# Token differences of k, v and q on VectorE instead of GpSimd, with one wide subtraction in the real part and new step orders

## The diff under test

GpSimd's difference goes, and with it GpSimd's steps "v" and "q". VectorE gets two steps per half and layer, `diff_kv` and `diff_q`. For q the operands are swapped, so that its difference has the opposite sign; the last product's real part is then a sum of pairs, done as one subtraction of twice the width and one addition, where there were two subtractions and one addition of single width. The five ORDER strings are new (cut here).

```diff
-    "dve": {"a": {"stats1", "ang_kv", "ang_q", "prep_stats", "route0", "hart", "proj",
+    "dve": {"a": {"stats1", "diff_kv", "ang_kv", "diff_q", "ang_q", "prep_stats", "route0", "hart", "proj",
...
-    "pool": {"a": {"stats1", "v", "q", "prep_stats", "stats2"}, "t": {"statsB", "q", "k", "rope"}},
+    "pool": {"a": {"stats1", "prep_stats", "stats2"}, "t": {"statsB", "q", "k", "rope"}},
...
-                if name in ("q", "v"):
-                    which = "q" if name == "q" else "kv"
-                    c = comps[n][:, ANGLES[which][0], :, :]
-                    at, end = max(h * HT, 1), (h + 1) * HT
-                    for k in range(h + 1):
-                        a_ended(pool, n, k, (which, l))
-                    nc.gpsimd.tensor_tensor(c[:, :, 1, at:end], c[:, :, 0, at:end], c[:, :, 0, at - 1:end - 1],
-                                            ALU.subtract).then_inc(diffed[n][h], 1)
...
+            def difference(n, h, l, name):
+
+                c = comps[n][:, ANGLES[name][0], :, :]
+                at, end = max(h * HT, 1), (h + 1) * HT
+                for k in range(h + 1):
+                    a_ended(dve, n, k, (name, l))
+                now, before = c[:, :, 0, at:end], c[:, :, 0, at - 1:end - 1]
+                V_.tensor_tensor(c[:, :, 1, at:end], *((before, now) if name == "q" else (now, before)), ALU.subtract).then_inc(diffed[n][h], 1)
...
                 if k == 14:
-                    tt(15, e[:, 0, :], w[:, 0, :], w[:, 1, :], ALU.subtract)
-                    tt(16, e[:, 1, :], w[:, 2, :], w[:, 3, :], ALU.add)
-                    tt(17, z[no][:, m], e[:, 0, :], e[:, 1, :], ALU.subtract)
+                    tt(15, e, w[:, 0:2, :], w[:, 2:4, :], ALU.subtract)
+                    tt(16, z[no][:, m], e[:, 0, :], e[:, 1, :], ALU.add)
...
+                if name in ("diff_kv", "diff_q"):
+                    difference(n, h, l, name[5:])
```

More of the change, by code:

```diff
@@ L73, in stream_a @@
     for l in range(L):
-        names = ["stats1", "norm1", "ln1_T", "kv", "k", "v", "turn_kv", "q", "ang_kv", "cos_kv", "turn_q",
+        names = ["stats1", "norm1", "ln1_T", "kv", "k", "v", "diff_kv", "turn_kv", "q", "ang_kv", "cos_kv", "turn_q", "diff_q",
                  "ham0", "ang_q", "cos_q", "ham1"]
@@ L170 @@
 ORDER = {
[L171 to L189, removed]
@@ L190 @@
-    "pool": "ababbadcabdcdadcbcabbadabccdcbdacdabbabcdcacdcbdababacabbdadtcdtttdtctdttttdctcttttttttttttttttttttttttt"
-           "tttttttttttttt",
-    "sp": "llblballalllddccbaballdlldccabbaccdlbballdattcdttttdctttttttttttttttttttttttttttt",
+    "pe": "aabbabababcdcdbadccsduucauabuudbuuuauubuubaubuaubuuauuuucuudubuauuuabcdaucbduuucdcuuuducuuddcuuuuucudcda"
+           "cudbaubuuababuabubuaubuuuabaucdcbuauddccudcdcuduccbcbuddabubadububuuaauuaaubcbcuuauabuauucuuuuucuucucbbb"
+           "auuauuabbuudadbabdadaduduuctuttttcutdudtuucdutuututuuttttutttuttttuuuuuttttutttttududutdtututdtdcucutctt"
+           "dutttttuuuttuctudttutcuttutttutuutuuttucutttuuuutttutuuutuuuutctututttuuttutuuuuutuuttttuttuutuuuuuttutu"
+           "ttttuututuuuttuutttuttttuuttttuutuuutututttutttttuutuututuutttutttttttututuuuutttutttuttuututuutututtuut"
+           "tututttuuututtuuutttutttttuuutuuttuutttuttuttttututtuuuutttutttutuuttuutttututt",
@@ new lines @@
+    "act": "ababababaaabbababbbacdacbpdpacdcdbscccucddddcuacudbdbaudbbaabbaaucuuacbabuudaabbabbaabacducbdaccuddddccu"
+           "bucdcdccdcddccudddcabadcbababababubuabaabababbaababudccbdccddccdduccccccdaducbcddbbbbbdduaddacaaaaubbbba"
+           "aubaaauabcaabcubabdccccuubbabubababbaaddaaddcddutttctdudddccdtctcdudtdtttttttuttttcdutctttttttutttttttut"
+           "tcttutdtdtdtuttttddtctttcutttddtttttttttutcttcttutctttutttttttutttutttccutttttttutttttututtttttuttuttttt"
+           "ttuttttuttttttttuttttttuuttttutttttuttttttttttuttttttutttttttttttuttttttttttutttuttttttttuttttutttuttttt"
+           "tttttttutttutttttttttttuttttttutttttttuttttttttttuttttu",
@@ new lines @@
+    "dve": "abaabbaabapbacbbadabpabababcaddbabpabacpbabapbapsbabababubauccadbadpbubduccducddcdcdcducpudcdbcudcdadacb"
+           "ucucdcudcdcudcdcbdabacdcdauaaubabababaubabubababababaubdbcacadubuababcbacdbauccabdbddcddcdcucdcdcdcdcdcd"
+           "cbcdbduadacducdcucdcabacdcbdbdbubabaababababababababacbcbaubdbabdabcabcbacacccaucdcacacducdcucdcbcdcdcbd"
+           "cadcadcududcdcduabaabubabubbaabababubabababababababababababubdaudadadudddcddbucbaattuddurrrrtdudrudttrtu"
+           "ttttcdddcdtdcuctcdudcdttcdttcudctttdudctdcdctcdcdtcducdudctutctctttcutcucututttuuttttttuuututttuuttttuud"
+           "tuuttuuduuututuuttttuttccuututtuutuuurttrtutuuttturuturturuuttutttuttutrututtutttuuttuttutuuttttuuttuttu"
+           "tuttttutttuuttuuttututtuuttttutuututuuttutuuttttutuutttutuuttttuuttutttuttututtuututttutttututututttt",
@@ L193 @@
+    "pool": "ababcddcababcdcdabbadccdbabacbadctdtttttttttdctttttttttttttttttttttttttttttttttttttttt",
+    "sp": "lalbbllllalldcdcbabacldlcldllbaalbcldcdabbattcttdttdtcttttttttttttttttttttttttttt",
 }
@@ L217 @@
 ANGLES = {"kv": (slice(1, 3), 0), "q": (slice(0, 1), 1)}
-HAM_OPS = 17
+HAM_OPS = 16
 R0_STEPS, R0_TOP, R1_STEPS = 14, 1, 27
```

## What the kernel has to compute

```python
def _to_quaternion(x):
    p1 = jnp.diff(x, axis=1, prepend=x[:, :1])   # difference of neighbouring tokens
    p2 = jnp.roll(x, 1, axis=2)                  # roll over the heads
    p3 = jnp.cos(x)
    return jnp.stack([x, p1, p2, p3], axis=-1)

def _attention(x, aw, ab, pw, pb):
    q, k, v = jnp.split((x @ aw + ab).reshape(B, S, H, 3 * HD), 3, axis=-1)
    qk = _hamilton(_to_quaternion(q), _to_quaternion(k))
    qkv_p = _hamilton(qk, _to_quaternion(v))     # only its real part reaches the output:
    ...                                          # a0*b0 - a1*b1 - a2*b2 - a3*b3
    a = out[..., 0] * (1.0 + 0.1 * _modulation(S))
    return a.reshape(B, S, E) @ pw + pb

def _layer(x, p):                                # 4 of these
    x = x + _attention(_layernorm(x, ln1w, ln1b), aw, ab, pw, pb)
    h = _layernorm(x, ln2w, ln2b)
    return x + jax.nn.gelu(h @ fw + fb, approximate=False) @ mw + mb
```

## The kernel as it stood

| what | value |
|---|---|
| time, median of 3 (lowest to highest) | 632.35 (627.6 to 650.69) |
| time of the profiled execution | 629.25 |
| its span, slowest core (core 7) | 627.1 |
| spans of the 8 cores | 618.0 to 627.1 |
| busy on core 7: TensorE / VectorE / ScalarE / GpSimd | 507.7 / 467.2 / 376.3 / 195.5 |
| chain that ended last, by engine | TensorE 44%, VectorE 29%, ScalarE 10%, GpSimd 10%, issue 5%, DMA 2% |

### Profiler output for the unedited kernel

The page is one execution under the profiler, slowest core; times in us unless marked ns, Lnnn a source line. Parts: engine busy times, 40 slices in busy tenths (PEclk is TensorE's granted clock), DMA queues, the critical chain, the costliest instruction groups (busy, mean ns, idle before and its releaser), DMA issues.

```text
span 627.1 us, 7773 instructions; the slowest of 8 cores (618.0 to 627.1 us)
## 1 busy us (share of the span) xinstructions
PE 507.7 (81%) x2292; PEld 291.3 (46%) x2292; DVE 467.2 (75%) x1253; ACT 376.3 (60%) x864; POOL 195.5 (31%) x259
## 2 busy tenths in 40 slices
PE   3325798887677778589977899999999988999986
PEld 2114364454344454256533566454445444545453
DVE  2687989987988889995899966666884556654463
ACT  3524765747456567536886677773755755655564
POOL 4341503224341534022452333321311333321230
PEclk9999999989978899789999999999999999998999
DMA  7162001405010021200212001110110111111000
GB/s 228 49 222 93 27 0 35 151 18 177 0 51 1 25 89 42 76 2 0 60 42 52 17 18 35 34 35 1 34 35 26 35 25 35 35 33 35 22 13 17
DMA packets 18025, 30.17 MB, mean 48 GB/s; under 512 B 3200, under 2 KB 11776, under 8 KB 16832
## 3 DMA queue, kind: packets, MB, share of 16 engines
q1 hardware_dynamic: 17984, 29.69, 16.3%
HBM read 14.47 MB, written 0.52 MB: 24 GB/s over the span
## 4 chain that ended last, share of the span: by engine, by line
PE 44%; DVE 29%; ACT 10%; POOL 10%; issue 5%; DMA 2%; SPq 0%; DVEq 0%; POOLq 0%; ACTq 0%
DVE arena L882 5%; PE bT L1101 5%; PE bC L1305 4%; PE bG L1285 4%; PE bT L1248 4%; PE bU L1296 4%; DVE acc L882 4%; PE bT L1231 4%; POOL rsA L557 3%; PE bT L1200 3%; DVE arena L1035 3%; DVE tmp L882 3%; DVE unit L1090 2%; DVE arena L1042 2%; PE bA L1119 2%
## 5 line engine op out<-in xcount | busy, mean ns | idle before, releaser
L598 POOL TENSOR_TENSOR arena<-arena,tables 128x512 f32<-128x512 f32 x32 | 44.2, 1381 | 163.4 <-DMA arena<-arena 161.0
L882 DVE TENSOR_TENSOR arena<-arena 128x512 f32<-128x512 f32 (+2 forms) x136 | 89.6, 703 | 0.6
L617 ACT ACTIVATE arena<-bT 128x512 f32<-128x512 f32 (+2 forms) x112 | 53.2, 502 | 40.6 <-PE bT L1101 35.3
L1285 PE MATMUL bG<-xn_f,w_g 128*128 128x512 f32 x132 | 71.4, 623 | 6.3 <-DVE unit L1084 3.1
L1305 PE MATMUL bC<-unit,w_d 128*128 128x512 f32 x132 | 70.0, 613 | 3.5 <-DVE unit L1090 3.4
L715 ACT ACTIVATE arena<-arena,nmax 128x256 f32<-128x256 f32 (+1 forms) x128 | 60.1, 471 | 20.0 <-DVE nmax L1042 19.8
L1101 PE MATMUL bT<-first,arena 128*128 128x128 f32 x332 | 54.6, 290 | 13.4 <-ACT arena L634 10.4
L555 POOL TENSOR_TENSOR veA<-mvA,epsT 128x2 f32<-128x2 f32 x36 | 14.8, 412 | 148.8 <-DVE mvA L773 148.8
L1042 DVE CUSTOM_DVE_ANT_0 arena<-bT,consts_b 128x256 f32<-128x256 f32 (+1 forms) x128 | 42.9, 386 | 22.7 <-PE bT L1200 22.7
L1101 PEld LDWEIGHTS bT<-first,arena 128*128 128x128 f32 x332 | 38.6, 146 | 41.3 <-issue 18.5
L1090 DVE TENSOR_TENSOR unit<-bU,unit 128x512 f32<-128x512 f32 x66 | 45.2, 685 | 7.9 <-PE bU L1296 5.4
(11 more groups left out here) (198 smaller groups left out, 1091.6 us busy)
## 6 DMA issues: line engine op xcount, KB each, us to landing
arena<-arena SPq DMA_DIRECT2D x128, 64.0 KB, 2.0
arena<-arena SPq DMA_DIRECT2D x8, 240.0 KB
comps<-comps SPq DMA_DIRECT2D x8, 240.0 KB
w_a<-in_w_qkv SPq DMA_DIRECT2D x1, 1536.0 KB, 6.9
w_g<-in_gate_w SPq DMA_DIRECT2D x1, 1088.0 KB, 7.1
w_u<-in_up_w SPq DMA_DIRECT2D x1, 1088.0 KB, 11.8
w_d<-in_down_w SPq DMA_DIRECT2D x1, 1088.0 KB, 5.9
w_fc<-in_fc_w SPq DMA_DIRECT2D x1, 1024.0 KB, 9.8
```

The costliest lines, as they stand in the source:

```text
L617: return nc.scalar.activation(dst, src, ACT.Copy)
L882: V_.tensor_tensor(dst, i0, i1, op).then_inc(ham[no][h], 1)
L1285: mm(bG[:, :], g, xn_f[n][:, :], start=True, stop=True).then_inc(g_full, 1)
```

## Forecast, written ahead of the run

The prediction took VectorE as nearly full in the first block and TensorE as full in the second, so losses could not be won back; +14 - 4 - 6 = +4 us gave 635 us, range 621 to 647.

## Timing with the edit

The edit hardly moved the run time (-0.42%).

The kernel takes 625.89 us after the change (median of 20 runs, 624.53 at the least) and 628.36 us before it (20 runs). The ratio is 0.9958 with a 95% interval of 0.9939 to 0.9977: a small gain, about 2.6 us, where 635 us and a loss of a few were forecast. The cores of one run differ in TensorE's granted clock and some runs are disturbed by it, so ratios are taken from undisturbed runs alone, and spans are compared between cores of like clock or as medians over the eight.

The account below looks back on a forecast made before the run.

Parts of the forecast that it names:

- the sign of the change: Whole kernel: the terms summed to +4 us, a slower kernel; 0.62 for within 2%, 0.18 faster, 0.20 slower by over 2%.
- VectorE bounds the first block's layers: First block's four layers: VectorE is the fullest engine, busy 56.7 of 60 us between 220 and 280, TensorE 45.4.
- The change adds 15.4 us to VectorE and saves 1.4 with the wide subtraction: VectorE's queue: 16 differences of 512 and 16 of 256 add 15.4 us, 16 wide subtractions save 1.4; net 14 more.
- The slow neighbour: VectorE's 512-wide angle steps, averaging 1.06 us and often beside GpSimd's difference, win back 4 us without it.
- The shorter chain: Differences on the chain that ended last become shorter VectorE steps, and layer norms' small steps stop queueing: 6 us back.
- The sum: Whole kernel: 14 us more VectorE work, less 4 and 6 us that come back, gives +4 us.
- the strongest to the other side: VectorE's extra work falls into its waits, about a tenth of the first 290 us; the kernel ends near 622 us.
- the whole 10 us of returns: The 4 us from VectorE's angle steps and 6 us from the chain, standing alone if waits absorb the extra work.
- The new orders: In the way to 622 us, they pack TensorE's expert work more densely beside the shorter chain; no size of their own.

## Looking back

### Why the prediction was wrong

The kernel became 0.42% faster (interval of the ratio 0.9939 to 0.9977), 628.36 to 625.89 us, where 635 us had been forecast. About 4 of the 9 us between forecast and result are the starting point: the 632.35 us of the profile before were the median of three runs, 20 gave 628.36. The rest is the sign of the change. The main cause of the gain is the move of the differences itself: with it alone, under the old orders and without the wide subtraction, the ratio is 0.9961 (0.9944 to 0.9979). It pays because GpSimd's work had been slowing VectorE's own, and because much of the work moved falls into VectorE's waits.

- **VectorE bounds the first block's layers: right in the large.** Without any differences VectorE was busy 6.4 us less until its last quaternion product, which came 5.0 us earlier (357.8 to 352.8). With every difference done twice on VectorE, 18.5 us more work made the median core 24.4 us slower, a part of it by a lower TensorE clock. It doesn't hold for every microsecond, as the last steps below show.
- **The change adds 15.4 us to VectorE and saves 1.4 with the wide subtraction: near.** Between a kernel without any differences and one with them on VectorE the busy time until the last product rose by 12.8 us (299.9 to 312.7). The wide subtraction alone took 2.0 us off the whole busy time and made nothing faster (ratio 1.0017, interval 0.9999 to 1.0034).
- **The slow neighbour gives 4 us back: right in kind, too small.** Only the angle steps had been counted, and for them it was right: on core 7 those of 512 took 15.9 us before and 11.7 with the differences gone. Other VectorE operations on SBUF are held up too, among them some with a single operand (one on four numbers a partition took 0.75 us beside a difference and 0.17 without): with the differences gone altogether, the same VectorE instructions were busy 6.4 us less (306.3 to 299.9). Put back as a subtraction of GpSimd's that nobody needs, the neighbour cost 12.7 us of VectorE's busy time and brought the ratio from 0.9952 to 1.0201.
- **The shorter chain gives 6 us back: not borne out as a term of its own.** With no differences VectorE waited as long as before (52.6 against 51.5 us), so no saving beyond the neighbour's 6.4 us is seen there. With GpSimd's differences one token wide the kernel took 9 us less (interval from 6 to 12), of which the neighbour explains 6 to 7; a part of the 6 us may be in the rest, but none of it is shown. That they stood on the chain that ended last didn't mean that their time was to be had on top of the neighbour's.
- **The step that failed: all of the net work was charged to the end.** The sum took 14 us of work at full price. Of the 12.8 us that the differences brought, 7.7 went into waits that VectorE had anyway (idle 52.6 to 44.9 us), and the last product came 5.2 us later than without any differences (352.8 to 358.0). Set against the 5.0 us that their leaving GpSimd had given (357.8 to 352.8), that leaves the median last product where it was (358.0). These are medians of one execution each, good to a few us: between cores of like TensorE clock the move brought the last product forward by some 1 to 4 us. The kernel with the move alone takes 0.39% less, 2.4 us; in which stage the median core wins its 1.1 us (621.8 to 620.7) isn't shown. The prediction had named this way, work that falls into VectorE's waits, as the strongest to the other side, but gave it only a minority's weight and the whole 10 us of returns with it, and expected the new orders to bring it about.
- **The new orders** had no part: the new code with the old orders has the ratio 0.9952 (0.9923 to 0.9982).

What stays open is why the first copy of the work found places in VectorE's waits and the second found none, though idle time was left (45.8 us, then 51.8). The second copy had to wait for the first and stood at the same places, and that was not varied.

### What to carry to other kernels

To move work from GpSimd to a full VectorE, first read what GpSimd's instruction costs VectorE today: compare the mean of one shape of operation where GpSimd is busy with its mean elsewhere, for all operations on SBUF, small ones with a single operand too, and not only the one that stands out. The price of the added work is then its duration less what fits into the waits next to it, while the same work off the chain but beside a full engine is not free: here GpSimd subtractions that nobody waited for cost 2.5%.

A row of the chain names where the time ran, not what would be saved if the piece were gone. A run with the piece left out costs little and says it.

### What the runs showed of the hardware

- A GpSimd subtraction of 256 or 512 elements a partition, done while VectorE is nearly full, holds VectorE back by 0.40 us on the average (12.7 us over 32); those of before by 0.21 us (6.8 us over 32). The price depends on what runs beside it: operations with an operand in PSUM kept their 0.66 and 0.41 us, while one on four numbers a partition with its single operand in SBUF took 0.75 us instead of 0.17. The hold works both ways: the four GpSimd subtractions that came second in a pair, beside VectorE's angle steps, took 1.48 us, the others of that width 1.04.
- The subtraction of 256 took GpSimd 0.61 us at the least and that of 512 mostly 1.04 us, against 0.42 and 0.68 us on VectorE. The Trainium skill, "GPSIMD Engine Reference", section "4.1 Engine selection", calls GpSimd about twice as slow for two-input operations; here it was 1.44 times at 256 and 1.53 times at 512, and about twice (1.48 us) only where VectorE's angle steps held it up.
- Work on the fullest engine had no single price. Two microseconds less on VectorE, in the place of greatest load, won nothing (ratio 1.0017, interval 0.9999 to 1.0034, with the wide subtraction alone), 6.8 us less over the whole kernel went with a median core 4.7 us faster, and 18.5 us more cost it 24.4.
